# The layer norms' reciprocal root: a power on POOL in place of Newton steps on DVE

## The diff under test

After norma's aggregate, DVE signals `var_ready`; POOL adds eps and raises the sum to the power -0.5 with a tensor_tensor against a constant tile, and signals `rstd_ready`; normb on DVE is now only the wait for it. In the last norm DVE's (x - mean) * gain still stands between the aggregate and that wait. In ORDER the first two residual steps, which are POOL's, come after the first norm's steps.

```diff
--- before.py
+++ after.py
@@ -41,7 +41,6 @@
 LN_SA, LN_CAQ, LN_CTX, LN_MOE, LN_1, LN_2 = range(6)
 ROW_BV, ROW_BO, ROW_LN = 0, 4, 8
 NROW = 14
-ROOT_GUESS, NEWTON = 0x5F3759DF, 3
 PRING = 6
 RAW = 2
 BANKS = 3
@@ -90,7 +89,7 @@
 COUNTED = ("max", "unit", "av", "fc1", "fc2", "wsplit", "wload")
 
 ORDER = """
-    resid 0 0; resid 0 1; norma sa; normb sa; norma ctx; normc sa; turn sa; normb ctx; normc ctx; kproj 0 1 0;
+    norma sa; normb sa; resid 0 0; resid 0 1; norma ctx; normc sa; turn sa; normb ctx; normc ctx; kproj 0 1 0;
     turn ctx; kproj 0 0 0; qproj 0 1 0; kproj 0 1 1; maskr; qproj 0 0 0; ckproj 0; vproj 0; kproj 0 0 1; qproj 0 0 1;
     qproj 0 1 1; max 0 0 1 *6; max 0 0 0 *16; max 0 0 1; mcols 0 0 0; max 0 0 1; mt 0 0 0; max 0 1 0 *2; unit 0 0 0;
     max 0 0 1 *2; unit 0 0 0; max 0 0 1 *2; unit 0 0 0; max 0 0 1; unit 0 0 0; max 0 1 0 *2; unit 0 0 0; max 0 1 0;
@@ -194,7 +193,7 @@
         ctxT = sb("ctxT", [128, 2, SP])
         stats = sb("stats", [128, len(NORMS), NT, 6])
         mv = sb("mv", [128, len(NORMS), NT, 2])
-        rstd = sb("rstd", [128, len(NORMS), 3, NT])
+        rstd = sb("rstd", [128, len(NORMS), 2, NT])
         hi_part = [sb(f"hi_part{i}", [128, S], f32r) for i in range(HI_PARTS)]
         q = [sb("q", [128, NG, S], f32r)] * 4
         k_st = [sb(f"k_st{i}", [128, 2, S], f32r) for i in range(2)]
@@ -214,6 +213,7 @@
         aT = sb("aT", [128, S])
         w_raw = [sb(f"w_raw{i}", [128, F]) for i in range(RAW)]
         w2 = [sb(f"w2{e}", [128, F]) for e in range(E)]
+        minus_half = sb("minus_half", [128, NT])
         exp_loaded = sb("exp_loaded", [128, 1])
         route_e = [sb(f"route_e{i}", [128, 7, HT, E]) for i in range(HALVES + 1)]
         route_1 = [sb(f"route_1{i}", [128, 9, HT]) for i in range(HALVES + 1)]
@@ -252,6 +252,7 @@
         expert_loaded = [sem(f"expert_loaded{e}") for e in range(E)]
         exp_in, exp_out, comb_ready = sem("exp_in"), sem("exp_out"), sem("comb_ready")
         final_ready, stored = sem("final_ready"), sem("stored")
+        var_ready, rstd_ready = sem("var_ready"), sem("rstd_ready")
         dve_chain, pool_chain = sem("dve_chain"), sem("pool_chain")
 
         def col(i, p=128):
@@ -383,6 +384,7 @@
             link(pool.memset(ident[:, :], 0.0))
             pool.affine_select(out=ident[:, :], in_=ident[:, :], compare_op=ALU.not_equal, fill=1.0, base=0,
                                pattern=[[-1, 128]], channel_multiplier=1).then_inc(ident_ready, 1)
+            pool.memset(minus_half[:, :], -0.5)
             for g in range(NG):
                 pool.memset(k_m[:, g, :, :].bitcast(f32), 0.0).then_inc(zeros_ready, 1)
             pool.memset(ctxT[:, :, :], 0.0)
@@ -423,6 +425,14 @@
                         pool.wait_ge(xhat_ready, ORD["normc", "ln1" if a == 3 else "ln2"] + 1)
                         link(pool.tensor_tensor(res[:, ts, :], xhat[:, ts, :], row(r0), ALU.mult))
                         pool.tensor_tensor(res[:, ts, :], res[:, ts, :], row(r0 + 1), ALU.add).then_inc(res_ready, 1)
+                elif s[0] == "norma":
+                    n = s[1:]
+                    i, ts = NORMS.index(n), tiles_of(n)
+                    p, nt = SE if n[0] == "ctx" else 128, ts.stop - ts.start
+                    v, y = rstd[0:p, i, 0, 0:nt], rstd[0:p, i, 1, 0:nt]
+                    pool.wait_ge(var_ready, ORD[s] + 1)
+                    link(pool.tensor_scalar(v, mv[0:p, i, 0:nt, 1], EPS, None, ALU.add))
+                    pool.tensor_tensor(y, v, minus_half[0:p, 0:nt], ALU.pow).then_inc(rstd_ready, 1)
                 elif s[0] == "maskr":
                     pool.wait_ge(mask_loaded, 32)
                     pool.tensor_copy(mask_r[:, 0:S], w_raw[0][:, :]).then_inc(masks_ready, 1)
@@ -837,7 +847,6 @@
                     i, ts = NORMS.index(n), tiles_of(n)
                     p, src, dst = (SE, ctx_x, ctx_hat) if n[0] == "ctx" else (128, x, xhat)
                     nt = ts.stop - ts.start
-                    v, y, sq = rstd[0:p, i, 0, 0:nt], rstd[0:p, i, 1, 0:nt], rstd[0:p, i, 2, 0:nt]
                 if s[0] == "norma":
 
                     if n[0] == "ctx":
@@ -856,24 +865,15 @@
                     link(ins)
                     for t in range(nt):
                         ins = dve.bn_aggr(mv[0:p, i, t, :], stats[0:p, i, t, :])
-                    link(ins)
+                    ins.then_inc(var_ready, 1)
+                    dve.wait_ge(var_ready, ORD[s] + 1)
                     if n[0] == "ln3":
 
-                        dve.scalar_tensor_tensor(xhat[:, 0, :], x[:, 0, :], mv[:, i, 0, 0:1], rows[:, ROW_LN + 4, :],
-                                                 ALU.subtract, ALU.mult)
+                        link(dve.scalar_tensor_tensor(xhat[:, 0, :], x[:, 0, :], mv[:, i, 0, 0:1],
+                                                      rows[:, ROW_LN + 4, :], ALU.subtract, ALU.mult))
                 elif s[0] == "normb":
 
-
-                    link(dve.tensor_scalar(v, mv[0:p, i, 0:nt, 1], EPS, 0.5, ALU.add, ALU.mult))
-                    link(dve.tensor_scalar(y.bitcast(i32), v.bitcast(i32), -0.5, ROOT_GUESS - 2 ** 22 - 2 ** 31,
-                                           ALU.mult, ALU.add))
-                    for _ in range(NEWTON):
-                        if nt == 1:
-                            link(dve.tensor_scalar(sq, y, y, v, ALU.mult, ALU.mult))
-                        else:
-                            link(dve.tensor_tensor(sq, y, y, ALU.mult))
-                            link(dve.tensor_tensor(sq, sq, v, ALU.mult))
-                        link(dve.scalar_tensor_tensor(y, sq, 1.5, y, ALU.subtract, ALU.mult))
+                    dve.wait_ge(rstd_ready, ORD[s] + 1)
                 elif s[0] == "normc":
                     for t in range(nt):
                         ins = dve.tensor_scalar(dst[:, ts.start + t, :], src[:, ts.start + t, :], mv[0:p, i, t, 0:1],
```

## What the kernel has to compute

```python
def _ln(x, g, b):                      # layer 0: before each block
    m = x.mean(-1, keepdims=True)
    v = ((x - m) ** 2).mean(-1, keepdims=True)
    return (x - m) / jnp.sqrt(v + EPS) * g + b
q = _ln(latents, sa_ln_g, sa_ln_b)
x = latents + _mha(q, q, ...)
qc, kv = _ln(x, ...), _ln(tokens, ...)
x = x + _mha(qc, kv, ...)
x = _fuse_moe(x, ...)                  # starts with _ln(x, moe_ln_g, moe_ln_b)
...
x = _layernorm(x + _attn(x, x, x, ...), ln1_g, ln1_b)            # layer 1: after each block
x = _layernorm(x + _attn(x, encoder_output, ...), ln2_g, ln2_b)
x = _layernorm(x + _moe(x, ...), ln3_g, ln3_b)
```

## Baseline

| what | value |
|---|---|
| time, median of 3 | 270.37 us (269.63 to 270.69) |
| the profiled execution: span | 268.9 us |
| cores | 266.5 to 268.9 us |
| PE busy | 220.7 us (82%), 1691 matmuls |
| DVE busy | 170.0 us (63%), 520 instructions |
| ACT busy | 130.0 us (48%) |
| POOL busy | 44.7 us (17%), 67 instructions |
| granted TensorE clock, mean over the cores' span | 0.891 to 0.915 |

### One profiled run, no edit

How to read it: one execution, slowest core, us unless ns; L and a number is a source line. 1 busy time by engine, 2 the same in 40 slices (tenths; PEclk the granted TensorE clock), 3 DMA queues, 4 the chain that set the end, 5 groups by cost and what they waited for, 6 DMA issues and landing times. The chain is left out here.

```text
span 268.9 us, 4677 instructions; the slowest of 8 cores (266.5 to 268.9 us)
## 1 busy us (share of the span) xinstructions
PE 220.7 (82%) x1691; PEld 177.0 (66%) x1691; DVE 170.0 (63%) x520; ACT 130.0 (48%) x245; POOL 44.7 (17%) x67
## 2 busy tenths in 40 slices
PE   0389697999999998798999999999699925647791
PEld 0389343757766755476899999999678614427791
DVE  7986999899876297585551346564679153345225
ACT  2019400646677846447955676802146711405950
POOL 8920637550000031001000000000000610001000
PEclk9999955799999999979999999999869965555999
DMA  6910785520000002000110233722000000000000
GB/s 162 271 37 0 162 207 165 155 97 0 4 0 2 0 5 98 0 2 0 49 52 4 73 112 89 203 75 78 1 0 2 2 0 0 0 2 2 0 0 10
DMA packets 7390, 14.26 MB, mean 53 GB/s; under 512 B 883, under 2 KB 1736, under 8 KB 7368
## 3 DMA queue, kind: packets, MB, share of 16 engines
q1 hardware_dynamic: 7368, 13.97, 18.4%
HBM read 12.86 MB, written 0.07 MB: 48 GB/s over the span
## 5 line engine op out<-in xcount | busy, mean ns | idle before, releaser
L517 ACT ACTIVATE P<-ps_sc 128x1024 f32<-128x1024 f32 (+2 forms) x46 | 43.6, 986 | 36.5 <-PE ps_sc L694 36.3
L933 DVE TENSOR_REDUCE m_raw<-ps_ring 128x1 f32<-128x512 f32 (+1 forms) x96 | 52.0, 594 | 5.2 <-PE ps_ring L632 2.7
L527 ACT ACTIVATE P<-ps_sc,cols 128x256 f32<-128x256 f32 (+1 forms) x96 | 33.7, 449 | 22.8 <-PE ps_sc L796 19.4
L809 PE MATMUL ps_ring<-w,P 128*128 128x128 f32 x320 | 38.2, 275 | 0.0
L809 PEld LDWEIGHTS ps_ring<-w,P 128*128 128x128 f32 x320 | 36.9, 192 | 0.2
L632 PE MATMUL ps_ring<-k_m,q 128*128 128x512 f32 x64 | 28.9, 547 | 2.1 <-DMA k_m<-k_st 1.6
L1061 DVE SCALAR_TENSOR_TENSOR x<-ps_ring,comb,x 128x128 f32<-128x128 f32 x39 | 12.2, 347 | 28.9 <-PE ps_ring L809 27.4
L474 ACT ACTIVATE hi_part<-ps_ring,cols 128x256 fp32r<-128x256 f32 (+2 forms) x40 | 18.0, 524 | 20.5 <-PE ps_ring L581 10.0
L632 PEld LDWEIGHTS ps_ring<-k_m,q 128*128 128x128 f32 x64 | 13.7, 226 | 12.4 <-DVE m_raw L933 7.4
L724 PE MATMUL ps_o<-P,v_aug 128*32 128x256 f32 (+1 forms) x384 | 21.5, 349 | 0.2 <-ACT P L517 0.2
L694 PE MATMUL ps_sc<-q,k_m 128*128 128x256 f32 x128 | 21.2, 295 | 0.0
(11 more groups left out here) (149 smaller groups left out, 392.1 us busy)
## 6 DMA issues: line engine op xcount, KB each, us to landing
w<-in_w SPq DMA_DIRECT2D x24, 256.0 KB, 3.6
watt<-in_watt SPq DMA_DIRECT2D x4, 512.0 KB, 5.0
w_raw<-in_w SPq DMA_DIRECT2D x8, 256.0 KB, 3.5
k_m<-k_st SPq DMA_DIRECT2D x8, 128.0 KB, 2.5
rows<-in_rows SPq DMA_DIRECT2D x1, 896.0 KB, 8.7
watt<-in_watt SPq DMA_DIRECT2D x4, 128.0 KB, 4.7
w_raw<-in_mask SPq DMA_DIRECT2D x2, 256.0 KB, 8.7
x<-in_x SPq DMA_DIRECT2D x1, 256.0 KB, 3.1
```

Source lines behind the costliest of these rows:

```text
L517: act.activation(P[t % PRING][0:p, :, 0:w], ps_sc[t % 2][0:p, :, 0:w], ACT.Exp, scale=float(HD) ** -0.5, **hidden_keys).then_inc(wide_done, 1)
L527: ins = act.activation(dst, src, ACT.Gelu, bias=col(COL_B1 + (L * E + e) * NC + c))
L809: ins = pe.matmul(bank[:, i * 128:(i + 1) * 128], hidden(P[t % PRING], L, c)[:, i * 128:(i + 1) * 128], w, start=c == 0, stop=c == NC - 1)
L933: dve.tensor_reduce(m_raw[i % 2][:, t, g, j:j + 1], bank[:, 0:S if a == 0 else S // HALVES], AX.X, ALU.max).then_inc(bank_done, 1)
```

## On the chip

The kernel now needs 1.1% more time.

The changed kernel takes 273.31 us (median of 4, 272.64 to 273.70); the kernel before took 270.23 us in the same comparison (269.63 to 270.69). The ratio is 1.0107, with a 95% interval of 1.0086 to 1.0129: about 2.9 us slower, where 265.2 us were forecast. Ratios leave out the executions in which one die ran longer at a lower clock, or that took over 1.5% more than the fastest of their kernel.

What follows compares the result with a forecast made beforehand. The prediction took chains of dependent DVE instructions on tiny tiles as the bound, not engine throughput. Gains of 1.2 + 1.2 + 1.4 + 1.2 + 0.8 = 5.8 us, rounded down to 5.2, gave 265.2 us, range 262.6 to 269.4.

Steps and rivals of the forecast that it cites:

- The strongest way to a slower kernel: POOL's power a slow routine, some 3 us a call; four serial norms lose 1.3 us each; about 276 us; slower: chance 0.09.
- a detour of 0.75 us: Two POOL instructions and two engine crossings replacing each Newton chain; the power estimated at 0.2 to 0.6 us.
- ln1, ln2 and ln3: The last layer's three norms, with nothing running beside them: gains of 1.2, 1.2 and 1.4 us.
- The head: Kernel start: power ahead of POOL's residual sums and casts, ready by about 14 us; gain 1.2 us despite stretched context instructions.
- The norms caq and moe: Norms of layer 0's middle, beside a busy PE: perhaps 0.8 us gain together.

## Looking back

### Why the prediction was wrong

**The main cause.** The change makes POOL wait, in its fixed order of work, for the variance of norm caq 0. That wait held POOL for 44.2 us, to 84.6 us, and six splits of expert weights together with the clearing of k_m stood behind it. The clearing moved from 95.9 to 100.9 us, onto a DVE instruction that feeds PE and that grew from 0.17 to 2.08 us (core 0; 0.44 to 2.55 over the cores); PE stood idle 1.0 to 3.1 us on every core and was granted 1.2 GHz for 6.8 to 23.9 us in the stretch that followed, against 0 or 3.4 us before. With only the six splits moved ahead of the wait the kernel took 269.5 us against 271.3 of the kernel before on the same chip (ratio 0.9915); as the change was made, the ratio is 1.0107. With the splits left late and only the clearing moved to a later place the ratio was 0.9915 too, leaving out two of seven executions that took 271.9 and 272.9 us. With only the wait put into the kernel before, it took 275.7 against 271.3 (1.016), mostly by another meeting: there the late splits stretched the Newton chain of the same norm, which the changed kernel no longer has. The prediction had no term for any of this.

**The strongest way to a slower kernel was to be a slow power, 3 us a call.** Wrong rival. The power took 0.58 us for one number per partition, 0.73 for two and 1.05 for four. I priced what the new instructions cost and what they free, and did not ask what stands behind a new wait on POOL. The trace before had the answer: POOL's last split began at 57 us, and caq 0's variance comes at 83.5 to 85.4.

**The 1.9 us of Newton steps were to become a detour of 0.75 us, which gives 1.2 + 1.2 + 1.4 = 3.8 us in ln1, ln2 and ln3.** Right mechanism, size too large. The detour measured 1.09 us (0.08 to POOL, 0.25 for adding eps, 0.07, 0.59 for the power, 0.10 back to xhat), and the gains 0.83 + 0.83 + 0.97 = 2.6 us. Of the 0.34 us too much most is the power: 0.59 us, where 0.75 less 0.19 for the first instruction and two crossings of 0.05 to 0.15 leaves 0.26 to 0.46. The eps instruction (0.25 for 0.19) and the gap of 0.07 behind it, which had no term, are the rest. In ln3 the eps instruction took 0.38 us beside DVE's xhat.

**The head was to give 1.2 us.** It gave nothing: the first xhat is transposed at 18.6 us before and 18.5 after (medians). PE's own timeline after, core 0, shows why:

```profile
16.74 1.97 PE L564 MATMUL ps_o<-ident 128*128 128x128 f32 x16
18.55 0.60 PE L558 MATMUL ps_ring<-ident,xhat 128*128 128x128 f32 x4
```

L564 is the warm-up: 20 multiplications of the identity that PE does before anything else. Their last one runs up to the transposes with no idle between. In the kernel before it was so on all eight cores (core 1: warm-up until 18.25, xhat ready at 17.59), after the change on seven of eight (on core 3 the warm-up was over at 14.86 and PE waited until 17.29), so DVE's chain hardly bounded the head; I read DVE's and POOL's rows there and not PE's. And POOL's residual sum, the context's power and the first cast, now beside the four xhat instructions, stretched these from 1.11 to 2.31 us together, as I had feared, so xhat ended at 17.34, a mere 0.25 us sooner. That fewer warm-up matmuls would set the head's gain free was not tried.

**The norms caq and moe were to give 0.8 us.** In the change as made they lose in the collision. With the six splits moved ahead of the wait, PE reached the transposes of caq 1 and moe 0 at 106.9 and 122.5 us, where it had been before (107.0 and 122.5); no gain showed. At caq 0 the trace says why: xhat was ready 1.9 us after the aggregate (core 0), where it had been 2.8 (core 1 of the kernel before), yet from the projection to these transposes PE took the same 5.9 us, as it was busy with other work. From moe 0's transposes to moe 1's every kernel with the power took 22.6 us, without it 22.2; by the projection ahead of ln1 this is made up again (93.3 us from moe 0 in the kernel before and with the splits moved, 92.9 after the change; medians), so it is no loss.

**The size of the loss.** The three norms return 2.6 us, the comparison shows 2.9 us more: some 5.5 us were lost on the slowest core, and moving the six splits ahead of the wait gave some 5 back. How it splits between idle and clock differs from core to core: at the second projection of layer 0's self attention the median core was 1.5 us late, and over the next 21 us a core at half clock for nearly all of it lost another 4.9 us (25.7 against 20.8 on core 1 of the kernel before). That the idle brings the half clock on is inferred from the runs in which both shrank together (half clock between 90 and 145 us: 4.3 us per core in the mean with the splits or the clearing moved, 11.9 after the change, 2.1 before); no run changed the one without the other. Which core draws that lot changed from run to run: the slowest core of the four executions was 0, 3, 1 and 1, each time one of the cores with a low granted clock (0.874 to 0.878, where the others had 0.865 to 0.916). A low clock alone does not make a core the last: in each of the four another core had a lower one still and ended 0.9 to 2.9 us sooner.

### What to carry to other kernels

Before a step is moved to an idle engine, list what stands behind it in that engine's order: the new wait delays all of it, and an engine that is idle for 37 us may be idle because it ran ahead. Put such a wait behind the work that needs nothing from it. And where POOL and DVE work at once, look for the small DVE instructions on PE's path: a bulk write on POOL can cost them its whole length, and an idle PE may go on to cost clock. It matters only where PE waits: before the change the same clearing met an earlier m_cols instruction of the same size, which took 0.8 us on all eight cores and ended with the clearing, and PE did not wait for it.

### What the runs showed of the hardware

A DVE instruction of 0.17 us took 2.08 us while POOL finished a subtraction and then a clearing of 1.80 us; it ended 0.04 us after the clearing. The clearing followed the subtraction without a gap that DVE could use (100.86 us, with the subtraction's end at 100.93 by the profile). The Trainium skill, in "SBUF — State Buffer", section "Who interferes with whom", says that DVE and GpSimd (POOL) share one pair of ports as an exclusive lock held for the whole instruction, taken by tensor_scalar in its two-port mode and by instructions with two SBUF inputs while GpSimd reads. This trace agrees: a tensor_scalar (0.17 to 2.08 us) and Newton products with both inputs in SBUF (0.16 to 1.13 us) were held, while the reductions of 128x308 over ps_ring, which read PSUM, took 0.46 to 0.48 us beside the splits as elsewhere. In which mode the tensor_scalar ran, the trace does not say.

An idle PE of 1.0 to 3.1 us near 101 us went with a granted clock of 0.50 that began at 101.3 to 103.8 us, within the idle or just behind it, and lasted 3.4 us at first on some cores and 23.9 us on another, from the same program; the length did not follow from the idle alone (up to 145 us core 1, with an idle of 3.13 us, ran 6.8 us at half clock, and core 5, with 2.10 us, ran 20.5).

A power on POOL takes 0.58, 0.73 and 1.05 us for 1, 2 and 4 numbers per partition, which I estimate as about 0.42 us plus 0.16 us a number.
